# A mixture-of-experts and attention block: the first tiles' order of work on TensorE, VectorE and ScalarE is changed

## What was changed

ScalarE takes over the copy of tile 0's x between its two halves of the first weight. VectorE takes tile 1's statistics between its two low splits of the first weight. The low split of the second weight moves from tile 0's activations to behind the low split of tile 2's x. The first down-projection is taken out of the loop and runs in four pieces: the two products with the weight's high half for the first 128 tokens, the same for the other 128, then the low half's product for each. TensorE multiplies the identity by itself 18 times ahead of `rank(0)` and 8 times ahead of `router(1)`; nothing reads the results. In the loop on VectorE the routing step is cut in two, `copy_xt` comes ahead of the first eviction, and `turn_keys` goes behind the second.

```diff
@@ -819,6 +819,9 @@
             for h in range(2):
                 act.wait_ge(s_w0_in[h], 16)
                 nc.scalar.mul(half_cols(w_shared[0], h), half_cols(w_stage[0], h), WS).then_inc(s_w0_hi[h], 1)
+                if h == 0:
+                    act.wait_ge(s_tr, 1)
+                    nc.scalar.copy(x_t[:, 0, :, :], tr16[:, :].rearrange("p (c n) -> p c n", n=TILE)).then_inc(s_xt, 1)
             act.wait_ge(s_bt_tr, 1)
             nc.scalar.copy(b_t[:, :], bt_ps).then_inc(s_bt, 1)
             act.wait_ge(s_bt, 1)
@@ -975,32 +978,42 @@
                 wait_ge(dve, s_hl, 2 * i - 1)
                 ve.tensor_tensor(x_half(i, 1), by_chunk(xn[par]), x_half(i, 0), ALU.subtract).then_inc(s_hl, 1)
 
+            def slots_first(r, bank=misc):
+
+                rpar = r % 2
+                rb, _ = chain(dve, s_rb, r * RB)
+                dve.wait_ge(s_rank, r + 1)
+                if r >= 2:
+                    dve.wait_ge(s_scat[rpar], 64 * (r // 2))
+                rb(ve.tensor_tensor(mask_sum[:, :], mask_sum[:, :], mask[rpar][:, 0, :], ALU.add))
+                rb(ve.tensor_tensor(slot_of[:, :, :], rk_ps(bank).rearrange("p (a e) -> p a e", a=SUB),
+                                    region[:, :].unsqueeze(1).to_broadcast([P, SUB, EXPERTS]), ALU.add))
+
+            def slots_rest(r):
+
+                rpar = r % 2
+                rb, rb_settle = chain(dve, s_rb, r * RB + 2)
+                rb_settle()
+                pos_r = pos_all[:, r * SUB * TOP:(r + 1) * SUB * TOP]
+                rb(ve.tensor_tensor(mask_sum[:, :], mask_sum[:, :], mask[rpar][:, 1, :], ALU.add))
+                rb(ve.tensor_tensor(picked[:, :, :, :], chosen[:, :, :, :],
+                                    slot_of[:, :, :].unsqueeze(2).to_broadcast([P, SUB, TOP, EXPERTS]), ALU.mult))
+                rb_settle()
+                rb(ve.tensor_reduce(pos_r, picked[:, :, :, :].rearrange("p a k e -> p (a k) e"), AX, ALU.add))
+                rb_settle()
+                rb(ve.tensor_copy(pos_i[rpar][:, :], pos_r))
+
             def front_b(norm=None, split=None, route=None, bank=misc):
 
 
                 if norm is not None:
                     normalize(norm)
                 if route is not None:
-                    r, rpar = route, route % 2
-                    rb, rb_settle = chain(dve, s_rb, r * RB)
-                    dve.wait_ge(s_rank, r + 1)
-                    if r >= 2:
-                        dve.wait_ge(s_scat[rpar], 64 * (r // 2))
-                    rb(ve.tensor_tensor(mask_sum[:, :], mask_sum[:, :], mask[rpar][:, 0, :], ALU.add))
-                    rb(ve.tensor_tensor(slot_of[:, :, :], rk_ps(bank).rearrange("p (a e) -> p a e", a=SUB),
-                                        region[:, :].unsqueeze(1).to_broadcast([P, SUB, EXPERTS]), ALU.add))
+                    slots_first(route, bank)
                 if split is not None:
                     split_x_lo(split)
                 if route is not None:
-                    rb_settle()
-                    pos_r = pos_all[:, r * SUB * TOP:(r + 1) * SUB * TOP]
-                    rb(ve.tensor_tensor(mask_sum[:, :], mask_sum[:, :], mask[rpar][:, 1, :], ALU.add))
-                    rb(ve.tensor_tensor(picked[:, :, :, :], chosen[:, :, :, :],
-                                        slot_of[:, :, :].unsqueeze(2).to_broadcast([P, SUB, TOP, EXPERTS]), ALU.mult))
-                    rb_settle()
-                    rb(ve.tensor_reduce(pos_r, picked[:, :, :, :].rearrange("p a k e -> p (a k) e"), AX, ALU.add))
-                    rb_settle()
-                    rb(ve.tensor_copy(pos_i[rpar][:, :], pos_r))
+                    slots_rest(route)
 
             def split_h(t, par, n=TILE, banks=range(BANKS)):
                 for b in banks:
@@ -1036,10 +1049,9 @@
                                         in1=w_shared[1][:, at:at + 1024], op0=ALU.mult, op1=ALU.subtract
                                         ).then_inc(s_wlo, 1)
 
-            copy_xt(0)
             split_w0_lo(0)
+            front_a(stat=1)
             split_w0_lo(1)
-            front_a(stat=1)
 
             dve.wait_ge(s_wr_in, 16)
             link, _ = chain(dve, s_wr, 0)
@@ -1054,10 +1066,7 @@
             front_a(route=0)
             copy_xt(1)
             front_b(route=0)
-            split_h(0, 0, banks=(0, 1))
-            split_w1_lo(0)
-            split_w1_lo(1)
-            split_h(0, 0, banks=(2, 3))
+            split_h(0, 0)
 
             def split_key_lo(h):
                 dve.wait_ge(s_kv_hi, 1 + h)
@@ -1079,13 +1088,18 @@
                 front_b(norm=i + 1)
                 split_h(i, i % 2, banks=(1,))
                 front_b(split=i + 1)
+                if i == 1:
+                    split_w1_lo(0)
+                    split_w1_lo(1)
+                split_h(i, i % 2, banks=(2,))
+                slots_first(i)
+                copy_xt(i + 1)
+                split_h(i, i % 2, banks=(3,))
+                evict_shared(i - 1, i - 1, part=0)
+                slots_rest(i)
+                evict_shared(i - 1, i - 1, part=1)
                 if i >= 4:
                     turn_keys(i - 4)
-                split_h(i, i % 2, banks=(2, 3))
-                evict_shared(i - 1, i - 1, part=0)
-                copy_xt(i + 1)
-                front_b(route=i)
-                evict_shared(i - 1, i - 1, part=1)
                 if i in (2, 3):
                     split_key_lo(i - 2)
                 if i == 5:
@@ -1412,6 +1426,11 @@
             nb = EXPERTS * HC + HC
             nc.tensor.transpose(bt_ps, b_rows[:, :], ident_f[0:nb, 0:nb]).then_inc(s_bt_tr, 1)
 
+            def keep_busy(count):
+
+                for n in range(count):
+                    mm(ps_v[:, 0:P], ident_h[:, :], ident_h[:, :], start=True, stop=True)
+
             def up_first():
 
                 wv = w_shared[0][:, :].rearrange("p (h c n) -> p h c n", h=2, c=DC)
@@ -1437,13 +1456,35 @@
             router(0)
             up_shared(0, 0, (3,))
             tr1(1)
+            keep_busy(18)
             rank(0)
+            keep_busy(8)
             router(1)
 
-            for i in range(1, NA):
+            def down_first(a, terms):
+
+                wv = w_shared[1][:, :].rearrange("p (h c n) -> p h c n", h=2, c=HC)
+                pe.wait_ge(s_hlo, BANKS)
+                for n in terms:
+                    wl, xl = TERMS[n]
+                    for c in range(HC):
+                        ins = mm(ps_y[a][:, :], h_split[0][:, xl, c, a * P:(a + 1) * P], wv[:, wl, c, :],
+                                 start=n == 0 and c == 0, stop=n == 2 and c == HC - 1)
+                return ins
+
+            up_shared(1, 1)
+            pe.wait_ge(s_whi, 1)
+            down_first(0, (0, 1))
+            rank(1)
+            tr1(2)
+            down_first(1, (0, 1))
+            pe.wait_ge(s_wlo, 2)
+            for a in range(SUB):
+                down_first(a, (2,)).then_inc(s_mm2, 1)
+            router(2)
+
+            for i in range(2, NA):
                 up_shared(i, i)
-                if i == 1:
-                    pe.wait_ge(s_wlo, 2)
                 down(i - 1, 1 - i % 2, w_shared[1], (0,))
                 rank(i)
                 tr1(i + 1)
```

## The program it belongs to

```python
xn = layernorm(x)                                  # x: 4096 tokens x 256
shared = gelu(xn @ Wfc_s + bfc_s) @ Wproj_s + bproj_s          # 256 -> 1024 -> 256
probs = softmax(xn @ Wr); topk_p, topk_i = top_k(probs, 2)     # 8 experts
routed = sum_e gate[:, e] * (gelu(xn @ Wfc[e] + bfc[e]) @ Wproj[e] + bproj[e])
attn = softmax(scale * (xn @ k^T)) @ v             # 1024 keys, 8 batches of 512 queries
out = x + attn + shared + routed
```

## Where the time went without the edit

| What | Value |
|---|---|
| profiled execution / its span | 771.95 us / 770.4 us |
| TensorE (PE) busy | 754.9 us, 98% of the span |
| VectorE (DVE) / ScalarE (ACT) busy | 470.0 us / 448.6 us |
| TensorE's first instruction | at 4.03 us |
| TensorE busy in the stretches 0 to 30 us / 30 to 140 us | 21.46 us / 107.22 us |
| granted TensorE clock from 18 to 21 us / from 22 to 140 us | 0.50 / 1.00 |
| 48 matmuls of one up-projection from 33.12 us on (tile 2) | 5.40 us |
| DVE: copy of tile 0's x / both halves of the second weight's low split | 0.69 us (from 8.12) / 2.35 us (from 20.30) |
| DVE: low split of the values in turn 5 | 2.28 us (from 79.66) |
| DVE: low split of tile 7's x, just before its transposes on PE | 0.70 us (from 86.72), PE at 87.48 |

### Profiler output for the unedited kernel

One profiled execution on the slowest core, in us unless ns is written; L12 is line 12 of the kernel. 1 busy time (PEld: TensorE's weight loads), 2 busy tenths in 40 slices (PEclk: granted clock), 3 DMA queues, 4 the chain that ended last, 5 costly groups with the idle time before them and its releaser, 6 DMA issues.

```text
span 770.4 us, 21336 instructions
## 1 busy us (share of the span) xinstructions
PE 754.9 (98%) x6937; PEld 643.6 (84%) x6937; DVE 470.0 (61%) x1162; ACT 448.6 (58%) x862; POOL 231.7 (30%) x272
## 2 busy tenths in 40 slices
PE   6999999999999999999999999999999999999998
PEld 5798876777777777999899988888888888888887
DVE  5878858888887797454544544444344444336776
ACT  5567447666668775465556555555544555544452
POOL 2445426656566752022112121221221221210000
PEclk9999999999999999999999999999999999999999
DMA  9547222657575958654533567546465646304564
GB/s 314 198 167 178 98 83 83 225 189 244 194 229 183 348 199 286 179 168 132 162 69 69 163 154 223 174 124 212 123 185 157 178 133 202 97 29 148 161 205 151
DMA packets 109949, 131.29 MB, mean 170 GB/s; under 512 B 64496, under 2 KB 91472, under 8 KB 103488
## 3 DMA queue, kind: packets, MB, share of 16 engines
q1 hardware_dynamic: 84784, 108.30, 46.0%
q0 software_dynamic: 6480, 17.77, 6.2%
q10 hardware_dynamic: 18624, 4.46, 2.8%
HBM read 89.32 MB, written 41.18 MB: 169 GB/s over the span
## 4 chain that ended last, share of the span: by engine, by line
PE 87%; DVE 5%; issue 2%; DMA 2%; ACT 1%; POOL 1%; SPq 1%; DVEq 0%; POOLq 0%; ACTq 0%
PE ps_v L1399 32%; PE ps_h L1379 31%; PE ps_v L1532 10%; PE ps_h L1468 10%; PE ps_t L1482 3%; DMA slots_x<-x_split,pos_i 1%; DVE h_split L1008 1%; ACT h L804 1%; DMA x_split<-slots_x 1%; POOL slots_x L712 0%; DVE x_t L920 0%; DMA prob<-k_pass 0%; PE ps_v L1406 0%; PE ps_v L1330 0%; DVE acc L1016 0%
## 5 line engine op out<-in xcount | busy, mean ns | idle before, releaser
L1008 DVE TENSOR_TENSOR h_split<-h,h_split 128x512 f16<-128x512 f32 (+1 forms) x224 | 142.4, 642 | 160.2 <-ACT h_split L810 159.8
L804 ACT ACTIVATE h<-ps_h,b_fc 128x256 f32<-128x256 f32 (+1 forms) x320 | 125.9, 444 | 156.2 <-PE ps_h L1379 156.2
L1379 PE MATMUL ps_h<-x_t,w_split 128*128 128x256 f16 (+1 forms) x1920 | 193.3, 261 | 0.7 <-DVE x_t L1209 0.6
L1399 PE MATMUL ps_v<-w_stage,h_split 128*128 128x256 f16 x1704 | 192.6, 273 | 0.1
L1379 PEld LDWEIGHTS ps_h<-x_t,w_split 128*128 128x128 f16 x1920 | 170.3, 98 | 18.2 <-DVE x_t L1209 0.8
L1399 PEld LDWEIGHTS ps_v<-w_stage,h_split 128*128 128x128 f16 x1704 | 166.3, 98 | 19.4 <-issue 0.3
L748 POOL DMA_INDIRECT tokens_y<-prob,to_i x71 | 74.1, 1044 | 325.5 <-DMA tokens_y<-prob,to_i 194.1
L810 ACT CAST h_split<-h 128x512 f16<-128x512 f32 (+1 forms) x224 | 130.8, 584 | 10.0
L1532 PE MATMUL ps_v<-v_split,p_t 128*128 128x256 f16 x768 | 88.8, 272 | 0.0
L804 ACT ACTIVATE h<-ps_h,b_t 128x256 f32<-128x256 f32 x128 | 53.4, 468 | 60.8 <-PE ps_h L1379 58.8
L1468 PE MATMUL ps_h<-k_t,x_t 128*128 128x512 f16 x384 | 88.1, 379 | 0.0
(11 more groups left out here) (157 smaller groups left out, 595.9 us busy)
## 6 DMA issues: line engine op xcount, KB each, us to landing
w_split<-wpack SPq DMA_DIRECT2D x17, 1024.0 KB, 5.7
w_stage<-wpack SPq DMA_DIRECT2D x17, 1024.0 KB, 5.3
wpack<-w_split SPq DMA_DIRECT2D x8, 1024.0 KB, 5.0
wpack<-h_split SPq DMA_DIRECT2D x8, 1024.0 KB, 5.0
y_rows<-tokens_y SPq DMA_DIRECT2D x32, 256.0 KB, 3.2
b_pj<-bias_e SPq DMA_DIRECT2D x40, 128.5 KB
w_stage<-in_L_ffn_Wfc_dram SPq DMA_DIRECT2D x4, 1024.0 KB, 7.6
scale_b<-key_scale SPq DMA_DIRECT2D x8, 512.0 KB, 8.0
```

What stands on the lines that cost most here:

```text
L804: ins = nc.scalar.activation(h32[:, hc, 0:n], ps_h[:, hc * TILE:hc * TILE + n], ACT.Gelu_apprx_tanh, bias=bias[:, hc:hc + 1], scale=1.0 / WS)
L1008: ve.tensor_tensor(h_split[par][:, 1, 2 * b:2 * b + 2, 0:n], h32[:, 2 * b:2 * b + 2, 0:n], h_split[par][:, 0, 2 * b:2 * b + 2, 0:n], ALU.s ...
L1379: ins = mm(ps_h[:, hc * TILE:hc * TILE + cols], wv[:, wl, c, hc * P:(hc + 1) * P], x[:, xl * DC + c, 0:cols], start=n == 0, stop=n == 3 * ...
L1399: ins = mm(ps_y[a][:, :], h_split[par][:, xl, c, a * P:(a + 1) * P], wv[:, wl, c, :], start=n == 0, stop=n == 3 * HC - 1)
```

## Measured

About level: a run takes 0.17% less time than it did.

The changed kernel takes 770.87 us (median of 22 runs, 769.92 to 771.36), the kernel before 772.24 us (median of 22 runs, 771.14 to 773.08). The ratio is 0.9983, with a 95% interval of 0.9977 to 0.9988: 1.4 us faster, or 0.17%. The profiled execution took 770.58 us.

The account below looks back on a forecast made before the run. The prediction took TensorE, busy for 98% of the span, as the bound. Its terms, 2.9 + 0.99 + 0.62 - 1.15 - 1.75 = 1.6 us, taken as 1.8 us, gave 770.7 us, with a range of 769.0 to 772.2.

Parts of the forecast that it names:

- The terms of the keys: Late key transposes cost about 1.15 us at tile 7's transposes and about 1.75 us ahead of the scores.
- The loop's gains: In the loop, the copy of x no longer stands behind the key transposes: waits of 0.99 and 0.62 us go.
- The rival that the prediction named: Clock still falls at tile 1 and again behind the new wait ahead of the scores, 1.23 us each: 773.2 us.
- the subtotal of 2.9 us: Start through tile 2: clock 1.23 us, earlier mask some 0.85 us, tile 2's shorter waits some 0.8 us.
- The clock's gain: Tile 1's up-projection: identity products fill the waits and the clock holds, 5.40 us instead of 6.63, giving 1.23 us.
- The mask's gain: Ahead of rank(0): VectorE reaches the mask some 0.85 us sooner, without the 0.69 us copy and with earlier statistics.
- the 0.8 us of shorter waits: Tile 2: the transposes' 1.06 us wait stays near 0.9, the router's 0.63 us wait goes, some 0.8 us.
- the prediction's sum, 1.6 us: Whole kernel: 2.9 + 0.99 + 0.62 - 1.15 - 1.75 = 1.6 us net gain, taken as 1.8 us.

## Looking back

### Why the prediction was right in its time, and wrong in one part of its sum

The main cause of the measured outcome: by tile 5 TensorE is 3.0 us ahead, because VectorE reaches the work that TensorE waits for sooner, and then the change's new place for the key transposes, behind the second eviction, makes TensorE wait 1.71 us ahead of the scores and 0.98 us ahead of tile 7's transposes. What is left is 1.4 us of 772. With the key transposes alone put back, the kernel took 768.07 us, 2.8 us less than the changed kernel's 770.87; with the first down-projection and the second weight's split alone put back, it took 772.25 us, as much as the kernel before.

- The forecast was 770.7 us in a range of 769.0 to 772.2; measured were 770.87 us. The gain is 0.17%; the forecast had given a gain of over 0.2% a chance of 0.56, and a time within 0.2% of the one before 0.37.
- The terms of the keys held. The prediction said that the last key transpose now starts behind an eviction that waits for TensorE, and put 1.75 us on it; the trace shows 1.71 us. It put 1.15 us on tile 7's transposes, because an earlier key transpose now delays the value split and all behind it; they wait 0.98 us. VectorE works in the order of its program, and each of the two waits comes from one 1.23 us transpose that now stands later in its turn.
- The loop's gains held. Tile 5's wait of 0.99 us and tile 7's router wait of 0.62 us are gone. The prediction's reason was that the copy of the transposed x no longer stands behind the key transposes. With the key transposes put back ahead of it, tile 5's router still did not wait: it was enough that the copy and the first routing steps now come ahead of the last activation split and the eviction.
- The rival that the prediction named, in which the clock falls at tile 1 and once more behind the new wait ahead of the scores (773.2 us), did not come. The granted clock read 1.00 in both places, and the first product of the scores took 2.75 us in both kernels.
- The step that failed is the subtotal of 2.9 us, the gain up to tile 2's up-projection; measured were 1.85 us. It counted 1.23 us for the clock, and "VectorE should reach the mask some 0.85 us sooner"; its last 0.8 us, a wait for the transposes that stays near 0.9 us and a router that no longer waits, came as forecast. The clock's gain is real in the row, 5.40 us instead of 6.63, but it is hardly a cause of the time: tile 2's transposes wait for VectorE, and what TensorE saves ahead of them it spends waiting. Without the identity products the clock fell to 0.50 and the up-projection took 6.86 us, but the wait of 0.90 us was gone, and the kernel took 770.99 us, 0.12 us more; of the 1.46 us by which the up-projection was longer, that trace shows some 0.4 us lost.
- The mask's gain did not happen, and in TensorE's rows it is what is missing: tile 1's up-projection started at 18.89 us, 0.28 us later than before (18.61) instead of 0.85 us sooner. The mask came at 17.39 us where it had come at 17.32, and the identity products then held the ranks until 17.99 us. VectorE did finish tile 1's statistics sooner, but its next step needs a result of GpSimd, and GpSimd stood behind a load of a bias.

GpSimd's timeline in the changed kernel, the sum of the biases and then the reciprocal deviation of tile 1:

```profile
11.89 0.73 POOL L717 TENSOR_TENSOR b_both<-b_both,b_pj 8x256 f32<-8x256 f32 x1 [5.87 <-DMA b_both<-in_L_ffn_bproj_dram]
12.59 0.70 POOL L690 TENSOR_TENSOR rstd<-var_eps,neg_half 128x2 f32<-128x2 f32 x1
```

And VectorE's timeline in the changed kernel, the step that waits for the second of these, and the mask:

```profile
13.32 0.73 DVE L973 TENSOR_SCALAR xn<-acc,mean_var,rstd 128x256 f32<-128x256 f32 x2 [0.37 <-POOL rstd L690]
...
17.39 0.17 DVE L965 TENSOR_TENSOR mask<-chosen 128x16 f16<-128x16 f32 x1
```

GpSimd's second operation has no wait of its own; the wait of 5.87 us ahead of the first, for the load, holds both. VectorE's statistics were ready at 10.83 us (10.66 + 0.17 us), and the operation that needs them started at 12.59 us.

- What did move tile 2 stands in the prediction only as the 0.8 us of shorter waits: the second weight's low split, 2.35 us of VectorE, no longer stands in front of tile 2's x. The low split of that x starts at 26.28 us instead of 28.27, which is 1.99 us sooner, and TensorE gains 1.85 us at its next up-projection. With that split and the two-piece down-projection put back, the transposes waited 2.14 us in spite of the full clock, and all of the gain was gone.
- That the prediction's sum, 1.6 us, which it rounded up to 1.8, came out near the measured 1.4 is in part luck. In the two profiled executions the start was overrated by 1.05 us, and against it stand 0.16 us more gained by tile 5 and 0.36 us less lost from there to tile 7, while the wait ahead of the scores cost 0.13 us more. The last 0.45 us came behind the scores, where all kernels here run the same program and the stretch took between 667.3 and 668.3 us in six executions.

The strict order of the queues on VectorE and GpSimd is what all of this turns on. The Trainium skill (PSUM — Partial Sum Buffer, section "Engine vs sequencer instructions") states that the queues of ScalarE, VectorE and GpSimd are strictly first in, first out. The rows of GpSimd agree, with the reciprocal deviation held from 10.83 to 12.59 us behind a load that it does not need.

### What to carry to other kernels

Before an engine's wait is filled or its work made faster, look for the next wait on the same engine: 1.2 us won on TensorE ahead of a wait for VectorE were worth 0.1 us in the median time (0.4 us in the trace), while 2.35 us moved out of VectorE's way to that wait, with the down-projection cut to suit, were worth 1.4 us. When an operation is moved later to clear the way for another, follow both to the one who needs them last; here one of the two moves, the copy and the first routing steps ahead of the eviction, was enough, and the other, the key transposes behind it, cost 2.8 us. A queue that works in order holds its later, urgent items behind a slow load, so an item that others wait for should not stand behind one that nobody needs yet; what that would give here was not tried.

### What was not expected of the hardware

The first matmuls of the changed kernel ran at about half speed in the profiled execution, and at full speed in the run with only the keys moved back, whose program is the same up to there. TensorE's timeline, 12 matmuls of the first up-projection, in the changed kernel and then with the keys back:

```profile
9.63 2.74 PE L1445 MATMUL ps_h<-x_t,w_shared 128*128 128x256 f16 x12 [0.98 <-ACT x_t L824]
```

```profile
9.19 1.48 PE L1445 MATMUL ps_h<-x_t,w_shared 128*128 128x256 f16 x12 [0.73 <-ACT x_t L824]
```

The clock in the stretches' view reads 1.00 from 9 to 12 us in both, so for these first matmuls the durations tell it, and that column does not. The Trainium skill (TensorE: Matmul & The Clock Gate, section "What's actually happening") states that how many slow matmuls a kernel begins with changes from run to run; the two runs here agree, with 2.74 and 1.48 us. Why it differed was not tried. It cost little: tile 2's up-projection started at 31.27 us behind the slow start and at 31.42 us behind the fast one, and both had to wait 0.90 us for VectorE. Counted from GpSimd's reciprocal deviation (12.59 and 12.97 us), the slow start is 0.23 us behind, 18.68 us against 18.45.
